# SyncE's loop turn put behind a tile load, and ScalarE's copy of a half's first tile put ahead of its row sums

## What was changed

SyncE's step is cut in two functions: the part up to the tile load (`tile_in`) and the part behind it, the units and stores (`behind_tile`). Their order stays as it was; the place where the hardware loop begins and ends moves from between steps 15 and 0 to between the two parts of step 14, behind the load of tile 15. In ScalarE's step the copy of a half's first tile moves from behind the last rows of the step to ahead of `rows(2, 5)`, which stands before the reading of TensorE's row sums (L868).

```diff
+            turn = STEPS - 2
+            for i in range(turn + 1):
+                tile_in(0, i, True, False)
+                if i < turn:
+                    behind_tile(0, i, True, False)
             with sp.Fori(1, B) as b:
-                for i in range(STEPS):
-                    step1(b, i, False, False)
+                for i in range(turn, STEPS):
+                    if i > turn:
+                        tile_in(b - 1, i, False, False)
+                    behind_tile(b - 1, i, False, False)
+                for i in range(turn + 1):
+                    tile_in(b, i, False, False)
+                    if i < turn:
+                        behind_tile(b, i, False, False)
+            for i in range(turn, STEPS):
+                if i > turn:
+                    tile_in(B - 1, i, False, False)
+                behind_tile(B - 1, i, False, False)
...
                 for e, q, kind, u in late(b, i):
                     unit(e, q, kind, u)
+                if tile_here and t2 == 0:
+                    if not (first and j2 == 0):
+                        act.wait_ge(t_maxed, m2)
+                    nc.scalar.copy(TACC[:, 0], V[:, j2 % SLOTS, :]).then_inc(t_maxed, 1)
                 rows(2, 5)
...
                     ins.then_inc(t_rows_up, 1)
-                if tile_here and t2 == 0:
-                    if not (first and j2 == 0):
-                        act.wait_ge(t_maxed, m2)
-                    nc.scalar.copy(TACC[:, 0], V[:, j2 % SLOTS, :]).then_inc(t_maxed, 1)
                 for e, q, kind, u in place(b, i, 0):
                     unit(e, q, kind, u)
```

More of the change, by code:

```diff
@@ L573, in units_in, with tile_in @@
                     unit_in(e, kind, u, sp)
-            def step1(b, i, first, last):
+            def tile_in(b, i, first, last):
                 if i + 1 == FIRST % STEPS and not last:
@@ L597, in step1, with behind_tile @@
                     sp.dma_start(V[:, slot, :], xt[b, k // T, k % T]).then_inc(x_in[slot], 16)
+            def behind_tile(b, i, first, last):
                 if first and i == 0:
@@ L655, in end @@
                             sp.dma_start(V[:, k, :], xt[0, 0, k]).then_inc(y_in[k], 16)
-            for i in range(STEPS):
-                step1(0, i, True, False)
-            with sp.Fori(1, B) as b:
-                for i in range(STEPS):
-                    step1(b, i, False, False)
+            turn = STEPS - 2
[3 more added lines that the diff above has]
+                    behind_tile(0, i, True, False)
+            with sp.Fori(1, B) as b:
+                for i in range(turn, STEPS):
[10 more added lines that the diff above has]
+                behind_tile(B - 1, i, False, False)
             for i in range(SECOND):
-                step1(B, i, False, True)
+                tile_in(B, i, False, True)
+                behind_tile(B, i, False, True)
             end()
```

## What the kernel has to compute

```python
def _branch(x5, w, g, b, axis):
    y = jnp.moveaxis(x5, axis, 1)
    p = jnp.stack([y.max(axis=1), y.mean(axis=1)], axis=1)
    z = lax.conv_general_dilated(p, w, window_strides=(1, 1, 1), padding=[(1, 1), (1, 1), (1, 1)], ...)
    mu = z.mean()
    var = ((z - mu) ** 2).mean()
    z = (z - mu) * lax.rsqrt(var + EPS) * g + b
    gate = jax.nn.sigmoid(z)
    return x5 * jnp.moveaxis(gate, 1, axis)
...
out = 0.25 * (y1 + y2 + y3 + y4)
...
x = x + _L0_conv_ref(_gn(x), ...)
```

## The kernel as it stood

| what | value |
|---|---|
| time, median of 3 runs | 3413.65 us (3410.15 to 3418.41) |
| the profiled execution, its own time | 3431.83 us |
| the profiled execution, its span | 3430.0 us |
| busy share of PE, DVE, ACT, POOL | 80%, 89%, 71%, 43% |
| the copy of a half's first tile, L910 | 16 of about 2.79 us |
| VectorE's idle time ahead of L1077, its first operation on a tile | 86.8 us |
| VectorE's idle time ahead of L1081, put down to L910 | 9.5 us |

### Profiler output for the unedited kernel

One profiled execution on the slowest core, in us unless ns is written; L12 is line 12 of the kernel. 1 busy time (PEld: TensorE's weight loads), 2 busy tenths in 40 slices (PEclk: granted clock), 3 DMA queues, 4 the chain that ended last, 5 costly groups with the idle time before them and its releaser, 6 DMA issues.

```text
span 3430.0 us, 46712 instructions
## 1 busy us (share of the span) xinstructions
PE 2748.3 (80%) x12388; PEld 1757.3 (51%) x12388; DVE 3050.3 (89%) x2850; ACT 2451.3 (71%) x6285; POOL 1481.9 (43%) x1297
## 2 busy tenths in 40 slices
PE   6788998999999999899899899557676566665565
PEld 4565776676676676676676676233333222222222
DVE  6999899899899899899899899239998888887888
ACT  4677677676777676786777777138887777776777
POOL 2697676677576676676676676400000000000000
PEclk8889999999999999999999999778888888888888
DMA  3256766675675775776775775688999999999998
GB/s 126 99 192 196 207 224 207 193 237 188 214 232 173 221 245 175 233 223 188 224 235 169 233 225 156 169 284 354 421 417 414 389 379 378 385 387 385 362 385 362
DMA packets 231866, 899.19 MB, mean 262 GB/s; under 512 B 80281, under 2 KB 141885, under 8 KB 176117
## 3 DMA queue, kind: packets, MB, share of 16 engines
q1 hardware_dynamic: 157205, 857.13, 70.0%
q10 hardware_dynamic: 72672, 36.25, 3.9%
q0 software_dynamic: 1712, 2.79, 0.5%
HBM read 575.64 MB, written 320.43 MB: 261 GB/s over the span
## 4 chain that ended last, share of the span: by engine, by line
POOL 30%; issue 23%; DMA 18%; ACT 8%; DVE 7%; PE 2%; SPq 2%; POOLq 1%; ACTq 0%; DVEq 0%
POOL S L743 10%; DMA S<-z_d 9%; DMA out<-S 7%; POOL S L756 6%; POOL S L752 5%; ACT S L950 3%; POOL S L749 3%; POOL S L771 3%; ACT S L925 2%; ACT S L975 2%; POOL S L766 2%; DVE S L1203 2%; PE PS L1363 2%; SPq L476 1%; DVE S L1127 1%
## 5 line engine op out<-in xcount | busy, mean ns | idle before, releaser
L1363 PE MATMUL PS<-S 112*128 112x448 bf16 (+1 forms) x2688 | 686.6, 412 | 409.9 <-DVE S L1203 404.0
L1257 PE MATMUL PS<-S 120*128 120x392 f32 (+3 forms) x2304 | 749.3, 477 | 71.5 <-DMA S<-p_d 70.6
L1282 PE MATMUL PS<-S 128*128 128x224 f32 x3584 | 753.9, 371 | 63.9 <-DMA S<-x 36.6
L1282 PEld LDWEIGHTS PS<-S 128*128 128x128 f32 x3584 | 710.4, 201 | 86.0 <-issue 50.8
L743 POOL TENSOR_TENSOR S<-S 128x2240 f32<-128x2240 f32 x96 | 476.2, 4960 | 502.3 <-DVE S L1090 500.5
L1363 PEld LDWEIGHTS PS<-S 112*128 112x128 bf16 (+1 forms) x2688 | 275.2, 110 | 767.0 <-DVE S L1203 462.9
L1257 PEld LDWEIGHTS PS<-S 120*128 120x128 f32 x2304 | 434.9, 194 | 301.5 <-issue 293.2
L848 ACT ACTIVATE S<-S 128x56 bf16<-128x56 f32 x2048 | 482.4, 238 | 63.0 <-issue 61.8
L1208 DVE SCALAR_TENSOR_TENSOR S<-S 128x3136 f32<-128x3136 f32 x128 | 446.1, 3485 | 44.2 <-ACT S L950 40.0
L1203 DVE TENSOR_TENSOR S<-PS,S 128x1344 f32<-128x1344 f32 (+1 forms) x384 | 454.6, 1237 | 10.4 <-PE PS L1363 10.3
L1099 DVE TENSOR_REDUCE S<-S 128x28 f32<-128x1568 f32 x256 | 442.2, 1767 | 0.0
(11 more groups left out here) (116 smaller groups left out, 2867.0 us busy)
## 6 DMA issues: line engine op xcount, KB each, us to landing
S<-x SPq DMA_DIRECT2D x256, 1568.0 KB, 10.9
out<-S SPq DMA_DIRECT2D x128, 1568.0 KB, 17.6
S<-p_d SPq DMA_DIRECT2D x768, 122.5 KB
p_d<-S SPq DMA_DIRECT2D x16, 3360.0 KB, 10.4
z_d<-S ACTq DMA_DIRECT2D x128, 196.0 KB, 7.5
S<-z_d SPq DMA_DIRECT2D x16, 1568.0 KB, 22.8
S<-p_d SPq DMA_DIRECT2D x174, 140.0 KB
p_d<-S SPq DMA_DIRECT2D x16, 1344.0 KB, 14.0
```

Of the source, the lines that this page charges most:

```text
L1257: last = nc.tensor.matmul(dst, band_[:, tap, :], src, start=(number == 0), stop=(number == TAPS - 1), skip_group_check=True)
L1282: ins = nc.tensor.matmul(PS[:, HSUM, 0:HB], IDN, V[:, i % SLOTS, ch * HB:(ch + 1) * HB], start=(ch == 0), stop=(ch == HW // HB - 1))
L1363: ins = nc.tensor.matmul(dst, GT[0:k, j % 2, s, :], SELR[0:k, j % ROWS, cols], start=(s == 0), stop=(s == 2))
```

## Expected

VectorE was taken to set the first pass's pace, about 16 us a step. Over seven boundaries, 0 to -1 us each for the turn and +0.5 to -1 for the copy gave about -2 us: 3411 us, range 3396 to 3430.

## Measured

Run time went up by 0.76%.

The changed kernel takes 3446.21 us (median of 5 runs, 3436.63 to 3451.71) against 3415.79 us before (5 runs, 3410.15 to 3419.63): a ratio of 1.0076, 95% interval 1.0059 to 1.0093. It is slower: the medians lie 30.4 us apart, and the ratio over all runs stands for 26 us. Its time lies above the range that was forecast.

A forecast was written before the change was run, and what follows sets the result against it.

The forecast's parts named there:

- The copy in second halves: ScalarE's copy for the first tile of a batch's second half, moved earlier: forecast to cost up to +0.7 us.
- the sum: Over seven batch boundaries: 7 x (0 to -1) us for the turn, 7 x (+0.5 to -1) for the copy, likeliest about -2 us.
- partly hidden where ScalarE waits for TensorE anyway: In ScalarE's step, the copy delays the reading of the row sums by up to 2.79 us, partly covered by existing waits.
- The copy in first halves: At the batch boundary, VectorE's 1.83 us wait goes, its 7.43 us wait grows by 1.8 us; net 0 to -1 us.
- VectorE's wait of 1.52 us at the batch boundary: VectorE's idle time at a batch boundary, claimed to follow from the 6.6 us loop turn making tile 0's load late.
- The turn of SyncE's loop: SyncE's 6.6 us gap, put ahead of 13.1 us of units: tile 0's load leaves unchanged, worth nothing or a microsecond.
- The slower side: Turn's code fetch behind a tile load takes 3 us longer, delaying tile 0 at six turns: about 3432 us; slower chance 0.24.

## Looking back

### Why the prediction was wrong

The main cause of the loss of 26 to 30 us is ScalarE's copy of the first tile of a batch's second half. It was moved ahead of ScalarE's reading of the row sums, which TensorE needs for its matmuls for the mean, and its 2.79 us made TensorE stand for 2.74 us there. Behind the stall the granted clock was 0.72 on average instead of 1.00, and the next twelve convolution matmuls took 6.04 instead of 4.47 us. With this one copy moved, and the first half's copy and SyncE's loop as before, the kernel took 3439.2 us against 3417.58 us, slower by 0.68%. With both copies moved to a later place, behind ScalarE's squaring pass and so past both results that TensorE waits for, it took 3418.72 us.

The prediction was 3411 us, with a change of about -2 us. Point by point:

- The copy in second halves was priced at "up to +0.7 us", with no row behind the figure, and the sum took both copies together as +0.5 us a batch at worst, 3.5 us in all. This is the step that failed and the term that was mis-sized: moving the copies cost 3.07 us a batch, 21 us in all. The reasoning took the 2.79 us as "partly hidden where ScalarE waits for TensorE anyway". What counts is how long before TensorE's mean matmuls the reading is done. In most steps that is 1.05 to 2.80 us, but in just this step it was 0.05 us before the change: TensorE came to the mean matmuls just when ScalarE had read the row sums. That TensorE would stand was not in the price, and neither was its clock, which added 1.57 us to the 2.74 us.
- The copy in first halves was forecast to give next to nothing: VectorE would no longer wait 1.83 us for it, and would wait as much longer for the normalisation behind it, where it stood for 7.43 us. That was right: with both copies moved a batch took 267.52 us, with the second half's alone 267.54 us, and 264.45 us before.
- VectorE's wait of 1.52 us at the batch boundary was put down to the late load of tile 0. That was wrong. It is 1.4 to 2.5 us at every boundary of every kernel, wherever the load was issued; the profile names "issue" as what ended it, so VectorE waited for nothing that the profile shows. It stands once a batch, at the start of VectorE's own loop body; that it is VectorE's own loop turn was not tested.
- The turn of SyncE's loop, moved from behind the units, the small loads for the convolution, to ahead of them, was said to be worth nothing or a microsecond, since SyncE issues three units without a pause and only the order of the turn's 6.6 us and the units' 13.1 us changes. What failed here is that the 13.1 us were taken as fixed: one issue of the eighteen stood at 3.51 us. Behind the turn the same three units left in 8.4 us, and tile 0 was issued 4.3 us sooner. But TensorE started on it later, on average 30.2 instead of 28.2 us behind the issue of tile 15. The DMA engines were busy without a gap from the units into tile 0, so it must have shared them with units that had not landed; before, they had all but run dry when it was issued. Before, the turn had overlapped the units' transfer; in its new place 6.2 us pass before the units are even issued. With the turn moved alone the kernel took 3425.88 us, slower by 0.29%, and about 1.1 us a batch in both the period and VectorE's idle time. That the turn's place costs this is measured; the way through the shared engines is read from the trace alone.
- The slower side was named for the turn alone: behind a tile load it was to take some 3 us longer and send tile 0 off 3 us later. That did not happen. The gap that the turn leaves was 5.8 to 6.5 us there, against 6.1 to 7.6 us in its old place, and tile 0 left sooner. TensorE did get the tile later, by 2.0 us on average, but in another way. The much larger way to the slower side, through TensorE, was not named.

The two parts taken alone add 3.07 + 1.07 = 4.14 us to a batch; together they add 4.02 us. So nothing of size is left unexplained in the first pass.

### What to carry to other kernels

Before an operation is moved ahead on an engine that has idle time, look at the very step it moves to and ask which other engine waits for the next result of this one: the mean says little, as the result was ready 0.05 us before TensorE wanted it in this step, and 1.9 us before on average. An in-order TensorE that is made to stand may pay again through its clock. A loop turn on a DMA-issuing engine cost less here where the queue still had bytes to move. An earlier issue is no gain if the DMA engines are what the load waits for, so read from issue to landing.

### What the runs showed of the hardware

- A turn of SyncE's hardware loop left a gap of 5.8 to 6.5 us between two DMA issues where it stood behind a tile load (12 turns, two kernels), and of 6.1 to 7.6 us where it stood behind three units (24 turns, four kernels). In each of these gaps the trace has one 8 KB packet of an instruction queue (q14); that the turn waits for it was not tested.
- The same issues did not always take the same time: the six transfers of one unit (L483) took 5.88 us to issue when they began 3.4 us behind the load of tile 15, and 2.64 us when they began 9.4 us behind it, with the same six transfers in between. All of the difference is one issue of 3.51 us; the others took about 0.29 us. That it stood because of what was still under way is likely, and not shown.
- Behind a stall of TensorE of 2.7 us a part of the next 6 us ran at the lower clock (mean 0.72 in the stretch shown): the twelve matmuls behind it took 5.9 to 7.3 us from batch to batch in the three kernels with this copy moved, against 4.47 us without the stall.
- The second pass, the same instructions in every kernel, took 1250 to 1267 us in the six profiled executions, from the pooling of the last tile to the end; that is a spread of more than half of the effect under study. The period of a batch told the kernels apart where the spans did not.
